# Attention and FP4 feed-forward block on one core: the head's transfers laid out anew, early work reordered, late statistics and their root moved into the batch loop

## The chip, the cores and the metric

The kernel runs on one core of a Trainium2 chip. The metric is the device time of one execution in microseconds (us), the median of several runs. The profile is of one further execution; its own span and its own time stand beside the median below.

The engines are PE (TensorE, matrix products), DVE (VectorE), ACT (ScalarE), POOL (GpSimd) and SP (SyncE, which here only issues transfers). Each runs its own instructions in order, and semaphores tie them together.

## What is computed

Sixteen batches of 512 tokens with 128 features; per batch:

```python
xn = layernorm(x)                                   # over the 128 features
q, k, v = xn @ Wq.T + bq, xn @ Wk.T + bk, xn @ Wv.T + bv   # 16 heads of 8; 4 heads of k and v
q, k = rope(q), rope(k)                             # t * cos + rotate_half(t) * sin
probs = softmax(q k^T / sqrt(8))                    # over the 512 keys
attn = (probs v) @ Wo.T + bo
gate, up = fp4(xn) @ fp4(w_gate).T, fp4(xn) @ fp4(w_up).T   # FF = 352
ffn = fp4(silu(gate) * up) @ fp4(w_down).T          # fp4: blocks of 16, scale = max|.|/6, round
out = x + attn + ffn
```

## The kernel before

Everything is one hand-written program per engine; no scheduler orders it. The batches run through a software pipeline. Step i of `iterate` (i from -2 to 16) works on several batches at once, by the letters that `stages(i)` gives: "A" normalises batch i+2 and makes its q, k and v; "B" computes the scores of batch i+1 only for their row maxima; "C" is the attention of batch i; "F" its feed-forward; "O" the output of batch i-1. "S" marks step -2, in which nothing but A of batch 0 runs, and "W" step -1, in which the quantised feed-forward weights are transposed and used for the first time. A step has 32 slots (`SLOTS`), and the table `UNITS` says in which slot a small product (a "unit") is done.

The **head** is what comes before the first score product: step -2, the functions `prepare`, and the start of step -1. In it
- SP loads x of batch 0, the identity, nine small weight and table tensors (all on the semaphore `s_w`) and the feed-forward weights `wf`; ACT issues the loads of the other 15 batches of x;
- DVE takes the layer norm statistics (`statistics`: a BN_STATS and a BN_AGGR per tile of 128 tokens, 4 tiles per batch). Batch 0 comes first. Sixteen tiles lie between the units of step -2 (`BETWEEN`), the other 44 in DVE's `prepare`. ACT takes one square root for batch 0 (`deviation`) and one for all the rest, DVE inverts them;
- PE makes xnT, k, q, qrot and v of batch 0; DVE adds bias and rope factors (`take`);
- q and k are each split into three bf16 parts whose sum is the f32 number (`split`, on POOL: kp and qp), stored to the scratch tensors `k_scr` and `q_scr` in HBM (`store_k`, `store_q`), and loaded back (`load_k`, `load_q`) so that K and Q hold 9 groups of 8 rows, one for each pair of parts: 72 rows of contraction. K comes in two halves of three DMAs each, Q in four groups of four heads. The DMAs of Q, K and q_scr begin, in their access patterns, with a dimension of 3, 3 and 4;
- `wf` is quantised: DVE takes block maxima and scales, POOL divides, DVE forms the rounding constant (`exponent`, `magic`), POOL adds and subtracts it and multiplies back (three tensor_tensor instructions over 1120 elements in POOL's `prepare`).

In step -1 DVE takes 32 maxima of 2 score tiles each (`maximum`), PE makes 64 score products into a ring of four PSUM banks (`NS`), so a score waits for a maximum two places back (`s_max`). In the full steps PE also makes the transposed scores (`scoresT`), the context products and the feed-forward, ACT the exponentials.

SP's queue in a step holds, in this order: gathers, the maxima rows (`load_max`), `store_k`, `store_q`, `load_q`, `load_k` and the output. Each DMA waits on SP for its own semaphores, and all that is behind it waits too.

## Time and profile before

| | us |
|---|---|
| median of 3 runs | 1072.78 (1072.47 to 1073.1) |
| profiled execution, its own time | 1071.6 |
| span of the profiled execution | 1069.8 |
| PE busy in the span | 1003.3 (94%) |
| DVE busy | 867.7 (81%) |
| ACT busy | 698.3 (65%) |
| POOL busy | 614.8 (57%) |

The span runs from the first to the last instruction of the trace. The profiled execution took 1.8 us more than its span, and the median of the runs stands 3.0 us over the span. Durations below come from this one execution. A matmul's end is modelled, so start-to-start distances tell more of PE than its durations. A full step takes 61.50 us; step -1 begins its scores at 38.1 us, and the last step's output ends the span.

### The profile page before, as it was taken

How to read it: one execution, taken by the hardware profiler on the slowest of the kernel's cores; microseconds unless marked ns; L12 is line 12 of the kernel's file. 1: busy time of each engine (PE TensorE's matmuls, PEld its weight loads, DVE VectorE, ACT ScalarE, POOL GpSimd, SP SyncE). 2: the span in 40 equal slices, each digit the busy share in tenths (PEclk: the TensorE clock that was granted, in tenths of full speed). 3: DMA queues.
4: the chain of work that ended last, by engine and by line, in shares of the span. 5: the costliest groups of instructions: out<-in, count | busy, mean ns of one | idle time of the engine just before them, and what ended most of it. 6: DMA issues, size and time to landing. Idle time of an engine off the chain costs nothing.

```text
span 1069.8 us, 16807 instructions
## 1 busy us (share of the span) xinstructions
PE 1003.3 (94%) x5705; PEld 385.6 (36%) x5705; DVE 867.7 (81%) x1209; ACT 698.3 (65%) x1369; POOL 614.8 (57%) x913
## 2 busy tenths in 40 slices
PE   2379999999999999999999999999999999999996
PEld 1123333434343343434334343434334343433333
DVE  5997989887888889788897978888898878888530
ACT  0006686676767767676777767677766767677693
POOL 5351847557483855647484664748375574845462
PEclk9977999999999999999999999999999999999999
DMA  6110111101111111101111110111111111110000
GB/s 229 62 43 34 45 39 39 55 28 54 34 57 40 41 47 31 55 30 56 42 48 40 36 57 28 50 44 55 38 38 53 29 54 34 56 40 2 12 13 32
DMA packets 36808, 48.58 MB, mean 45 GB/s; under 512 B 16497, under 2 KB 23410, under 8 KB 36722
## 3 DMA queue, kind: packets, MB, share of 16 engines
q1 hardware_dynamic: 34562, 43.56, 12.0%
q10 hardware_dynamic: 2160, 3.93, 1.0%
q8 instruction: 46, 0.75, 0.3%
q14 instruction: 40, 0.33, 0.1%
HBM read 33.59 MB, written 12.58 MB: 43 GB/s over the span
## 4 chain that ended last, share of the span: by engine, by line
PE 79%; DVE 12%; issue 2%; DMA 2%; ACT 2%; SPq 1%; POOL 1%; POOLq 0%; DVEq 0%
PE cps L542 21%; PE scT L530 18%; PE sc L517 18%; DVE negm L742 8%; PE misc L484 6%; PE misc L506 4%; PE misc L492 2%; PE misc L456 2%; PE misc L497 2%; DVE gt L772 1%; PE sc L530 1%; ACT probs L647 1%; PE misc L458 1%; PE misc L471 1%; PE misc L447 1%
## 5 line engine op out<-in xcount | busy, mean ns | idle before, releaser
L742 DVE TENSOR_REDUCE negm<-sc 128x2 f32<-128x1024 f32 x512 | 605.6, 1212 | 127.8 <-PE sc L517 125.6
L647 ACT ACTIVATE probs<-scT 128x512 f32<-128x512 f32 x960 | 521.5, 595 | 230.3 <-PE scT L530 225.6
L517 PE MATMUL sc<-K,Q 72*128 72x512 bf16 x1024 | 358.3, 393 | 37.4 <-DVE negm L742 19.3
L530 PE MATMUL scT<-Q,K 75*128 75x512 bf16 x960 | 366.8, 384 | 2.5 <-ACT probs L647 2.5
L542 PE MATMUL cps<-probs,V 128*32 128x512 f32 x2048 | 275.1, 609 | 0.5 <-ACT probs L647 0.5
L530 PEld LDWEIGHTS scT<-Q,K 75*128 75x128 bf16 x960 | 94.5, 98 | 243.7 <-ACT probs L647 175.3
L938 POOL TENSOR_TENSOR hh<-gt,up 128x352 f32<-128x352 f32 x64 | 59.5, 930 | 167.6 <-ACT up L631 106.0
L517 PEld LDWEIGHTS sc<-K,Q 72*128 72x128 bf16 x1024 | 99.4, 99 | 143.3 <-DVE negm L742 56.1
L927 POOL TENSOR_TENSOR hh<-hh,hmag 128x704 f32<-128x704 f32 x32 | 53.7, 1680 | 84.8 <-DVE hmag L703 84.8
L923 POOL TENSOR_TENSOR hh<-hh,hst 128x704 f32<-128x704 f32 x32 | 44.3, 1385 | 60.9 <-DVE hst L799 60.9
L542 PEld LDWEIGHTS cps<-probs,V 128*32 128x32 f32 x2048 | 40.4, 108 | 90.5 <-ACT probs L647 58.3
L506 PEld LDWEIGHTS misc<-wdT,hT 128*128 128x128 f32 (+1 forms) x384 | 47.7, 192 | 26.6 <-ACT hT L635 13.5
L929 POOL TENSOR_TENSOR hh<-hh,hmag 128x704 f32<-128x704 f32 x32 | 53.5, 1673 | 2.5
L506 PE MATMUL misc<-wdT,hT 128*128 128x128 f32 (+1 forms) x384 | 53.5, 283 | 0.7 <-ACT hT L635 0.7
L772 DVE SCALAR_TENSOR_TENSOR gt<-th,gs 128x352 f32<-128x352 f32 x64 | 42.2, 659 | 8.8 <-ACT th L640 8.8
L484 PE MATMUL misc<-wgT,xqT 128*128 128x352 f32 x128 | 49.0, 464 | 0.0
L484 PE MATMUL misc<-wuT,xqT 128*128 128x352 f32 x128 | 48.4, 459 | 0.0
L619 ACT COPY mrow<-misc 48x128 bf16<-48x128 bf16 x64 | 16.5, 258 | 45.8 <-PE misc L447 33.8
L931 POOL TENSOR_TENSOR hh<-hh,hst 128x704 f32<-128x704 f32 x32 | 44.5, 1391 | 2.5
L898 POOL TENSOR_TENSOR qs<-qs,qp 128x512 f32<-128x512 f32 x32 | 37.7, 1177 | 2.7
L647 ACT ACTIVATE probs<-sc 128x512 f32<-128x512 f32 x64 | 33.2, 602 | 6.5 <-PE sc L530 6.5
L893 POOL TENSOR_SCALAR qp<-qs 128x512 bf16<-128x512 f32 x48 | 32.6, 679 | 4.2
(111 smaller groups left out, 1023.0 us busy)
## 6 DMA issues: line engine op xcount, KB each, us to landing
Q<-q_scr SPq DMA_DIRECT2D x64, 288.0 KB
q_scr<-qp SPq DMA_DIRECT2D x48, 128.0 KB
K<-k_scr SPq DMA_DIRECT2D x96, 48.0 KB
rep<-d_scr SPq DMA_DIRECT2D x16, 256.0 KB, 3.2
out<-ob SPq DMA_DIRECT2D x16, 256.0 KB, 2.0
x_all<-x ACTq DMA_DIRECT2D x15, 256.0 KB, 7.4
k_scr<-kp SPq DMA_DIRECT2D x48, 32.0 KB
Q<-mrow SPq DMA_DIRECT2D x64, 12.0 KB
```

Of the source, the lines that this page charges most:

```text
L484: return nc.tensor.matmul(misc[:, 0:FF], xqT[:, k * P:k * P + P], (wgT if kind == "gate" else wuT)[:, :], start=True, stop=True)
L506: nc.tensor.matmul(misc[:, t * P:t * P + P], hT[0:n, c, t * P:t * P + P], wdT[0:n, c, :], start=c == 0 and t == 0, stop=False)
L517: nc.tensor.matmul(sc[:, q % NS, :], Q[0:KC, par, h, t * P:t * P + P], K[0:KC, par, h // GH, :], start=True, stop=True).then_inc(s_sc, 1)
L530: nc.tensor.matmul(transposed(b, e), K[0:KM, par, g, c * P:c * P + P], Q[0:KM, par, GH * g + j, :], start=True, stop=True).then_inc(s_scT, 1)
L542: last = nc.tensor.matmul(cps[32 * j:32 * j + 32, :], V[:, par, c, g, :], probs[:, (4 * m + j) % NP, :], start=m % 8 == 0, stop=m % 8 == 7 ...
L647: nc.scalar.activation(probs[:, e % NP, :], transposed(b, e), ACT.Exp, scale=SCALE).then_inc(s_exp, 1)
L742: nc.vector.tensor_reduce(negm[:, g, col:col + 2], sc[:, q % NS:q % NS + 2, :], AX.X, ALU.max, negate=True).then_inc(s_max, 1)
L772: nc.vector.scalar_tensor_tensor(gt[:, k % 2, :], th[:, k % 2, :], 1.0, gs[:, k % 2, :], ALU.add, ALU.mult).then_inc(s_u, 1)
L927: nc.gpsimd.tensor_tensor(v, v, mag, ALU.add).then_inc(s_t, 1)
L929: nc.gpsimd.tensor_tensor(v, v, mag, ALU.subtract).then_inc(s_t, 1)
L931: nc.gpsimd.tensor_tensor(blocks(v), blocks(v), each(st[:, 1, :]), ALU.mult).then_inc(s_q, 1)
L938: nc.gpsimd.tensor_tensor(hh[:, par, k, :], gt[:, k % 2, :], up[:, k % 2, :], ALU.mult).then_inc(s_h, 1)
```

## The change

- **x.** SP loads batch 0, the identity, the three tensors of k (their own semaphore `s_wk`), the other six, then x of batches 1 to 5 (`EARLY` = 6), and the x of batches 6 to 15 only after all of batch 0's Q and K (`load_rest`). ACT issues one DMA alone, `wf`, as its first instruction.
- **Q, K, q.** `q_scr` is stored in four DMAs (one for each group of heads, all three parts in each, with its own semaphore `s_qw[g]`) and no longer in three (one for each part). The leading dimension of the source of a Q load is 24 (it was 3), that of a K load 8 (it was 3), that of a q store 32 (it was 4). In step -2 both halves of K are loaded ahead of the q stores.
- **q of batch 0** is added and split on DVE (`split_first_q`); from batch 1 on it stays on POOL.
- **wf.** DVE's maxima and scales come right after batch 0 is normalised, POOL's first product ahead of `split_k`, DVE's rounding constant between k and q; POOL's other three products follow in POOL's prepare step, as before.
- **Statistics** are in three groups (`GROUPS`): batch 0; batches 1 to 5, of which batch 1 lies between q and qrot and batches 2 to 5 (16 tiles) in `prepare`; and batches 6 to 15 (40 tiles), two tiles in each of seven slots (`STAT_SLOTS`) of the steps 0, 1 and 2. The root of the last group is not taken on ACT but on DVE: 16 instructions over 128x40 (four of them reciprocals), one per slot from slot 6 on of step 3 (`root_step`).
- PE and DVE no longer wait for POOL's memsets in the head (`s_ones`).

```diff
@@ constants
-FIRST, REST = slice(0, TT), slice(TT, NB * TT)
-BETWEEN, SOME = ("xnT", "k", "q", "qrot"), 4
+EARLY = 6
+GROUPS = (slice(0, TT), slice(TT, EARLY * TT), slice(EARLY * TT, NB * TT))
+STAT_SLOTS = (4, 9, 19, 21, 23, 26, 30)
+ROOT_BATCH = 3
+ROOT_FIRST, ROOT_STEPS = 6, 16
@@ SP
-            lead = [[0, 3], [step, n]] if inner is None else [[step, n], [0, inner]]
-            return bass.AP(tensor=scr.tensor, offset=offset, ap=lead + [[1, width]])
+            return bass.AP(tensor=scr.tensor, offset=offset, ap=[[step, n], [0, times], [1, width]])
-            for dst, src in ((wkk, wkkT), (bks, bk2), (rk, rope_k), (wq, wqT), (wqr, wqrT), (bqs, bq2),
-                             (rq, rope_q), (wv, wvT), (bv, bv_rows)):
+            for dst, src in ((wkk, wkkT), (bks, bk2), (rk, rope_k)):
+                sp.dma_start(dst[:], src).then_inc(s_wk, 16)
+            for dst, src in ((wq, wqT), (wqr, wqrT), (bqs, bq2), (rq, rope_q), (wv, wvT), (bv, bv_rows)):
                 sp.dma_start(dst[:], src).then_inc(s_w, 16)
-            sp.dma_start(wf[:], w_ffn).then_inc(s_wf, 16)
+            load_x(sp, 1)
+            for b in range(2, EARLY):
+                load_x(sp, b)
@@ load_k
-                                 repeated(k_scr, j * 32 * S + 2 * half * S, HD, KV * S, 2 * S)
+                                 bass.AP(tensor=k_scr.tensor, offset=2 * half * S,
+                                         ap=[[KV * S, HD], [32 * S, 3], [1, 2 * S]])
@@ store_q
-            def store_q(b, j):
-                sp.wait_ge(s_qp, 3 * b + j + 1)
-                sp.dma_start(q_scr[:, j, :, :], qp[:, j, :]).then_inc(s_qw, 16)
+            def store_q(b, g):
+                sp.wait_ge(s_qp, 3 * b + 3)
+                sp.dma_start(q_scr[g, :, :, :].rearrange("j r s -> r j s"),
+                             qp[32 * g:32 * g + 32, :, :]).then_inc(s_qw[g], 16)
@@ DVE
+            def split_first_q():
+                dve.wait_ge(taken["qrot"], 1)
+                nc.vector.tensor_tensor(qs[:, :], qc[:, :], qs[:, :], ALU.add).then_inc(s_qadd0, 1)
+                dve.wait_ge(s_qadd0, 1)
+                for j in range(3):
+                    nc.vector.tensor_scalar(qp[:, j, :], qs[:, :], 1.0, 0.0,
+                                            ALU.mult, ALU.add).then_inc(s_qp, 1)
+                    if j < 2:
+                        dve.wait_ge(s_qp, j + 1)
+                        nc.vector.tensor_tensor(qs[:, :], qs[:, :], qp[:, j, :],
+                                                ALU.subtract).then_inc(s_qr1, 1)
+                        dve.wait_ge(s_qr1, j + 1)
...
+                    if 0 <= i < ROOT_BATCH and n in STAT_SLOTS:
+                        first = EARLY * TT + 2 * (len(STAT_SLOTS) * i + STAT_SLOTS.index(n))
+                        statistics(range(first, min(first + 2, NB * TT)))
+                    if i == ROOT_BATCH and 0 <= n - ROOT_FIRST < ROOT_STEPS:
+                        root_step(n - ROOT_FIRST)
```

On SP, from the first store of k of batch 0 to the first store of batch 1 (k_scr and q_scr are the scratch tensors, kp and qp the bf16 parts). First the rows of before, then those of the change:

```order
L363 DMA k_scr<-kp 4x32x128 x3
L359 DMA q_scr<-qp 4x32x512 x3
L372 DMA Q<-q_scr 72x1x2048
L353 DMA K<-k_scr 24x1x1024 x3
L372 DMA Q<-q_scr 72x1x2048 x3
...
L375 DMA k_scr<-kp 4x32x128 x3
L363 DMA K<-k_scr 24x1x1024 x6
L370 DMA q_scr<-qp 32x3x512 x4
L383 DMA Q<-q_scr 72x1x2048 x4
L325 DMA x_all<-x 128x512 x10
```

All six K loads now stand ahead of the q stores, and the ten late x loads behind the last Q load.

On DVE, the end of the head, from k of batch 0 (kk) to the first maxima (negm); before, then the change:

```order
L711 TENSOR_REDUCE wst<-probs 128x70
...
L678 BN_STATS probs<-x_all 128x6 x44
L681 BN_AGGR mv_all<-probs 128x2 x44
L699 TENSOR_SCALAR probs<-probs 128x1120
L703 TENSOR_SCALAR probs<-probs 128x1120
...
L741 TENSOR_SCALAR probs<-probs 128x1120
L745 TENSOR_SCALAR probs<-probs 128x1120
L800 SCALAR_TENSOR_TENSOR qc<-misc,bqs,rq 128x512
...
L832 TENSOR_TENSOR qs<-qc,qs 128x512
L835 TENSOR_SCALAR qp<-qs 128x512
L839 TENSOR_TENSOR qs<-qs,qp 128x512
```

The rounding constant of wf (L741, L745; probs holds wf at that time) moved from behind the statistics to between k and q, and the split of q (L832 to L839) is new here.

On POOL, from the split of k (kres, kp) on; before, then the change:

```order
L898 TENSOR_TENSOR kres<-kres,kp 128x128
L893 TENSOR_SCALAR kp<-kres 128x128
L910 TENSOR_TENSOR qs<-qc,qs 128x512
L893 TENSOR_SCALAR qp<-qs 128x512
...
L1028 TENSOR_TENSOR probs<-probs,wst 128x1120
L1031 TENSOR_TENSOR probs<-probs 128x1120
...
L1099 TENSOR_TENSOR probs<-probs,wst 128x1120
L989 TENSOR_TENSOR kres<-kk 128x128
...
L1105 TENSOR_TENSOR probs<-probs 128x1120
L1107 TENSOR_TENSOR probs<-probs 128x1120
L1109 TENSOR_TENSOR probs<-probs,wst 128x1120
```

The split of q is gone from the head, the first product of wf (L1099) stands ahead of k, and the three others (L1105 to L1109) directly behind it.

## Rows read from the trace of the kernel before

**Rows 1.** Stretches: length, busy PE, PEld, DVE, ACT, POOL, clock, DMA share, GB/s.
```profile
0.00:15.00 15.00, 1.35 (x12) 1.00 (x16) 2.87 (x16) 2.46 (x4) 5.94 (x13) 1.00 0.88 304
32.00:38.00 6.00, 0.00 (x0) 0.00 (x0) 5.56 (x52) 0.35 (x1) 0.76 (x1) 1.00 0.19 78
240.90:302.40 61.50, 60.81 (x357) 23.72 (x357) 52.62 (x68) 43.47 (x86) 37.55 (x57) 1.00 0.13 43
```
**Rows 2.** The chain in order of time, head and step -1: start, us, what.
```profile
6.16 8.45 DMA bv<-bv_rows
...
15.82 2.02 PE misc L456 x2
...
26.28 3.25 DMA q_scr<-qp
...
31.86 6.11 DMA K<-k_scr
...
41.58 3.67 DVE xn L728 x4
```
**Rows 3.** The timeline of the head: start, us, engine, line, operation, idle before.
```profile
8.28 0.58 ACT L622 COPY xnT<-misc 128x512 f32<-128x512 f32 x1 [2.63 <-PE misc L452]
...
14.74 1.08 PE L465 MATMUL scT<-xnT,wkk 128*32 128x128 f32 x16 [6.50 <-DMA bv<-bv_rows]
...
16.64 0.45 POOL L917 TENSOR_TENSOR kres<-kk 128x128 f32<-128x128 f32 x1 [10.00 <-DVE kk L760]
...
18.98 0.30 POOL L893 TENSOR_SCALAR kp<-kres 128x128 bf16<-128x128 f32 x1
...
21.47 1.31 DVE L711 TENSOR_REDUCE wst<-probs 128x70 f32<-128x1120 f32 x1
...
22.46 1.15 POOL L898 TENSOR_TENSOR qs<-qs,qp 128x512 f32<-128x512 f32 x1
22.82 0.85 DVE L693 TENSOR_SCALAR wst<-wst 128x70 f32<-128x70 f32 x1
23.59 0.18 DVE L694 TENSOR_SCALAR wst<-wst 128x70 f32<-128x70 f32 x1
...
24.31 8.54 DVE L678 BATCH_NORM_STATS2 probs<-x_all 128x6 f32<-128x128 f32 x44
...
32.77 2.99 DVE L681 BATCH_NORM_AGGREGATE mv_all<-probs 128x2 f32<-128x6 f32 x44
35.67 0.71 DVE L699 TENSOR_SCALAR probs<-probs 128x1120 uint32<-128x1120 uint32 x1
...
39.85 2.54 POOL L1033 TENSOR_TENSOR probs<-probs 128x1120 f32<-128x1120 f32 x1
...
42.48 2.10 POOL L1035 TENSOR_TENSOR probs<-probs,wst 128x1120 f32<-128x1120 f32 x1
```
**Rows 4.** One instruction of DVE in the stretch 42 to 43 us, columns as above.
```profile
42.41 2.25 DVE L728 TENSOR_SCALAR xn<-x_all,mv_all,rstd_all 128x128 f32<-128x128 f32 x1
```
**Rows 5.** The timeline of SP's DMA issues in the head.
```profile
29.55 0.78 SPq L372 DMA_DIRECT2D Q<-q_scr  x1
30.38 2.16 SPq L353 DMA_DIRECT2D K<-k_scr  x3
```
**Rows 6.** The page's part 6: KB of one, us from issue to landing.
```profile
rep<-d_scr SPq DMA_DIRECT2D x16, 256.0 KB, 3.2
```
**Rows 7.** DVE in a full step (timeline, 241 to 303 us).
```profile
272.64 1.11 DVE L728 TENSOR_SCALAR xn<-x_all,mv_all,rstd_all 128x128 f32<-128x128 f32 x4
...
283.87 0.35 DVE L818 RECIPROCAL xst<-xst 128x32 f32<-128x32 f32 x1
...
288.49 0.75 DVE L752 SCALAR_TENSOR_TENSOR qc<-misc,bqs,rq 128x512 f32<-128x512 f32 x1 [0.42 <-PE misc L456]
```
**Rows 8.** PE in a full step (timeline, 286 to 308 us).
```profile
305.70 0.39 PE L517 MATMUL sc<-K,Q 72*128 72x512 bf16 x1 [0.52 <-DVE negm L742]
```
**Rows 9.** The chain in the second half of step 0.
```profile
131.82 2.35 DVE negm L742 x2
```

More of the change, by code:

```diff
@@ L235, in block_kernel @@
         s_mp = sem("m_parts_ready")
-        s_qw = sem("q_parts_stored")
+        s_qw = [sem(f"q_parts_stored{g}") for g in range(KV)]
         s_kw = sem("k_parts_stored")
@@ L419, in body, with load_rest @@
                     load_q(i + 2, par, 3)
-                    load_k(i + 2, par, 1)
-            iterate(sp, body)
+                    if "S" not in st:
+                        load_k(i + 2, par, 1)
+            def load_rest():
+                for b in range(EARLY, NB):
+                    load_x(sp, b)
+            iterate(sp, body, load_rest)
             sp.wait_ge(s_out, 16 * NB)
@@ L583, in _, with deviation @@
         def _(act):
+            act.dma_start(wf[:], w_ffn).then_inc(s_wf, 16)
             act.wait_ge(s_set, 1)
             nc.scalar.activation(warm[:, :], eps[:, :], ACT.Sqrt, bias=eps[:, 0:1])
-            for b in range(1, 8):
-                load_x(act, b)
-            def deviation(group, tiles):
+            def deviation(group):
+                tiles = GROUPS[group]
                 act.wait_ge(s_mv, group + 1)
@@ L671, in _, with statistics @@
             nc.vector.memset(eps[:], EPS).then_inc(s_set, 1)
-            def statistics(tiles, group):
+            def statistics(tiles):
                 for t in tiles:
@@ L681, in statistics, with root_step, invert_deviation @@
                     last = nc.vector.bn_aggr(mv_all[:, t, :], bstat[:, t, :])
-                if group is not None:
-                    last.then_inc(s_mv, 1)
-            def invert_deviation(group, tiles):
+                    if t + 1 in [g.stop for g in GROUPS]:
+                        last.then_inc(s_mv, 1)
+            def root_step(k):
+                late = GROUPS[2]
+                v, r, s = var[:, :], root[:, :], std_all[:, late]
+                if k:
+                    dve.wait_ge(s_root, k)
+                else:
+                    dve.wait_ge(s_mv, 3)
+                if k == 0:
+                    ins = nc.vector.tensor_scalar(v, mv_all[:, late, 1], 1.0, EPS, ALU.mult, ALU.add)
+                elif k == 1:
+                    ins = nc.vector.tensor_scalar(r.bitcast(U32), v.bitcast(U32), 1, 0,
+                                                  ALU.logical_shift_right, ALU.bitwise_or)
+                elif k == 2:
+                    ins = nc.vector.tensor_scalar(s, r, ROOT, 0.0, ALU.mult, ALU.add)
+                elif k == ROOT_STEPS - 1:
+                    ins = nc.vector.reciprocal(rstd_all[:, late], s)
+                elif k % 4 == 3:
+                    ins = nc.vector.reciprocal(r, s)
+                elif k % 4 == 0:
+                    ins = nc.vector.tensor_tensor(r, r, v, ALU.mult)
+                elif k % 4 == 1:
+                    ins = nc.vector.tensor_tensor(s, r, s, ALU.add)
+                else:
+                    ins = nc.vector.tensor_scalar(s, s, 0.5, 0.0, ALU.mult, ALU.add)
+                ins.then_inc(s_root, 1)
+            def invert_deviation(group):
+                tiles = GROUPS[group]
                 dve.wait_ge(s_std, group + 1)
@@ L716, in prepare, with weight_magic @@
                 nc.vector.reciprocal(wst[:, 3, :], wst[:, 2, :]).then_inc(s_wq, 1)
-                statistics(range(REST.start + SOME * len(BETWEEN), NB * TT), 1)
+            def weight_magic():
                 dve.wait_ge(s_wq, 4)
@@ L721, in prepare @@
                 magic(wmag[:, :]).then_inc(s_wq, 1)
-                invert_deviation(1, REST)
+            def prepare():
+                statistics(range(2 * TT, EARLY * TT))
+                invert_deviation(1)
             def normalise(b, par):
@@ L846, in body @@
                     if "S" in st and n == 3:
-                        dve.wait_ge(s_w, 16 * 9)
-                        dve.wait_ge(s_ones, 7)
-                    if "S" in st and n in us and us[n][0] in BETWEEN:
-                        first = REST.start + SOME * BETWEEN.index(us[n][0])
-                        statistics(range(first, first + SOME), None)
+                        weight_scales()
+                        dve.wait_ge(s_wk, 16 * 3)
+                    if "S" in st and n in us and us[n][0] == "k":
+                        weight_magic()
+                        dve.wait_ge(s_w, 16 * 6)
+                    if "S" in st and n in us and us[n][0] == "q":
+                        statistics(range(TT, 2 * TT))
+                    if "S" in st and n in us and us[n][0] == "qrot":
+                        split_first_q()
+                    if 0 <= i < ROOT_BATCH and n in STAT_SLOTS:
[3 more added lines that the diff above has]
+                        root_step(n - ROOT_FIRST)
                     if n == 2 and "A" in st:
@@ L911, in split_q @@
                 pool.wait_ge(s_qadd0, b + 1)
-                gate(pool, s_qw, 3 * 16 * b)
+                for g in range(KV):
+                    gate(pool, s_qw[g], 16 * b)
                 split(qs[:, :], qs[:, :], lambda j: qp[:, j, :], s_qr1, b, s_qp)
@@ L1001, in body @@
                     quotient_h(i, 0, par)
-                if "A" in st:
+                if "A" in st and "S" not in st:
                     split_q(i + 2)
```

57 lines of the change are left out of this document (30 added, 27 removed).

## The prediction, made before the changed kernel was run

> **What bounds the kernel now.** I read the stretches first. A full step of 61.50 us has PE busy for 60.81 and DVE for 52.62 [rows 1]: the steps from 179 us on are PE's, and nothing in the change shortens PE's work there. The head is another matter: until 38.1 us PE has made only the few products of batch 0. So the gain must come from the head, and the bill, if there is one, from what moves into the steps.
>
> The chain in order of time [rows 2] gives the head in five pieces. k's product starts at 14.74 though xnT was copied by 8.86 [rows 3]: the wait is for the last of nine loads on one semaphore (bv, 8.45 us from issue to landing). Then q and qrot on PE, the add and split of q on POOL up to 26.3, the q store until 29.55, and the Q and K loads until 37.97 (the last K DMA alone is in the chain for 6.11). The stretch 32 to 38 shows what those loads do: 78 GB/s at a DMA share of 0.19, which is 3 of 16 engines [rows 1]. Behind the first score the chain is DVE's: maxima, and 3.67 us for normalising batch 1 [rows 2], work that takes 1.11 us in a full step [rows 7].
>
> **The head, worked through.** xnT is there at 8.9, as before.
>
> *k and the weights.* Ahead of bv there are now some 1.8 MB (x of batch 0, the weights, and wf on ACT's queue) where seven batches of x stood. At the 304 GB/s of the first 15 us [rows 1] that is 5.9 us, so all small weights are there by 8 to 9. k's product runs 8.9 to 10.0 (1.08), q's 10.0 to 12.0 (2.02), qrot's to 14.
>
> *DVE and POOL up to the split.* wf's maxima (1.31), two small scales (0.18 each) and a reciprocal, put at 0.6, run from 7.0 to 9.4. POOL's product with the reciprocals costs what its twin does, 2.10, and ends at 11.5; k's split, 2.64 from 16.64 to 19.28 before [rows 3], stands behind it. DVE forms the rounding constant meanwhile (0.71 and about as much again) and both engines slow each other a little: constant at 13.5, k's parts at 14.5 to 15.2. Then DVE takes q (0.75 [rows 7]), makes four statistics (0.26 a tile by 8.54 plus 2.99 for 44 [rows 3], with releases 1.3) and takes qrot: the split of q can begin at 16.2.
>
> *The split of q on DVE* is three two-input instructions and three one-input ones over 512 elements. By 0.71 for 1120 elements at the one-input form [rows 3] the latter cost 0.4; the former, one element a cycle like the other two-input ones, I put at 0.65: 3.2 us. But POOL runs its three products over wf (2.54, 2.54, 2.10) just then, from 15.2 on. What such a product does to DVE stands in three places. A scale of 70 elements took 0.85 instead of 0.18, and ended as POOL's 1.15 us subtraction begun at 22.46 did. An xn instruction begun at 42.41 took 2.25 us [rows 4], until 44.6, when POOL's L1035 (42.48, 2.10) ended; the one before it had waited for L1033 [rows 3]. So DVE waits for the whole POOL instruction, gets one of its own in, and POOL's next, ready at that moment, goes ahead of DVE's second. Laid over the new order: add of q waits to 17.7, done 18.3; POOL 18.3 to 20.8; first part 21.2; POOL to 23.3; the other four 25.3. I take q's parts at **25.3**, one us before the old 26.3 and not six.
>
 By it the maxima would lose nothing to the added POOL work, and the q split would lose all that I charge; where a reader expects only the 3.2 us of work, the sum would be 5.9 us better in this term, before the queue below.
>
> *Store and load.* SP issues the four q stores (an issue by the K row is 0.72: 2.16 for three [rows 5]) from 25.3 to 28.2. A store took 3.25 from issue to the end of the wait [rows 2], so the first group is there when SP is free. Load of Q group 0: issued 28.2. Its landing is not in the trace in the new layout. Bounds: the old one, 29.55 to 37.97 for Q and half of K together, of which Q alone is 295 KB at 78 GB/s, 3.8 us, and a latency of 2.3, which is rep's 3.2 less 262 KB at 304 GB/s: 6.1; and the nearest transfer whose leading dimension is 16, that same rep, 256 KB in 3.2 us [rows 6]. The new leading dimension is 24, so I take 3.4 and keep 6.1 as the other end. K needs no place here: its parts are stored by 18.4, and its six loads issued by 22.7 lie under the q split. First score at **31.6** instead of 38.1: 6.5 us. DVE is free in time: v's bias, 16 statistics (4.2) and the root on ACT end near 30.6.
>
> The Trainium skill ("DMA: Bandwidth & Descriptors", how many engines) says that a DMA runs on the largest number up to 16 that divides the slowest dimensions of both sides: 3 for the old Q load, as the share of 0.19 shows, 12 for the new one. An estimate by it: 295 KB at four times 78 GB/s is 0.9 us plus the page's 2 us, 2.9 in all, which would add 0.5 us to the gain.
>
> *Step -1.* The four POOL products end near 23, before DVE normalises batch 1: 3.67 becomes 1.11 at most, a gain of **2.6**. The rest of the step is DVE's maxima and unchanged. Ten x loads now pass SP between the Q loads and batch 1's stores; at 0.7 each SP is done by 39, and k of batch 1 comes later than that. Head and step -1 together: **9.1**.
>
> **The steps.** *Statistics*: two tiles cost 0.52 and a release, 0.6. Seven such places in each of the steps 0 to 2, 12.6 us of DVE (12 really, as 20 pairs do). PE hides most: DVE waits for PE ahead of many maxima. Two places aren't covered. Slot 9 is followed by q's take, which waits only 0.42 [rows 7], and from there DVE runs without a gap to the maximum for which PE waits 0.52 at 305.70 [rows 8]; what exceeds 0.42 reaches PE: 0.2 to 0.3 a step. In the second half of step 0 there is no output work, PE is faster, and DVE's maxima from 131.82 on are in the chain [rows 9]: slot 23 falls in it whole, slot 21 with a rest, 0.7. Sum 3 x 0.25 + 0.7 = **1.5**.
>
> *The root*: 12 instructions at the 0.18 of a small scale [rows 3] and four reciprocals at 0.35 [rows 7] and releases, 4 us over 16 slots. The slots 6 to 10 have 0.42 of cover for 1.1; the seven of slots 11 to 17 lie in the stretch without a gap, 1.7; slots 18 to 21 are covered. That is 2.4, and POOL works all that time, so that some of the ten exposed instructions wait for it as above: 0.6 more. **3.0**, with ends 1 (only the gapless slots, minus overlap) and 5.
>
> *Stores of q in full steps* wait for the third part, and four pass SP ahead of a load_max: it is one us later for scores that come some 13 us on. Faster Q and K loads are hidden there. Both nothing; if that cover were gone, 1 us a step.
>
> **Sum**: 1069.8 - 9.1 + 4.5 = 1065.2 as the span; with the 3.0 by which the median stands over it, **1068.2**.
>
> **Rivals.** *(a) DVE gets its split through* (POOL's products begin later or DVE is never behind them). Then q's parts are there at 19.5, but SP still has K loads until 22.7 and then four stores: Q goes out at 25.6, first score 29.0. Gain 9.1 + 2.6, minus 4.5: 1065.6. For it: POOL's start hangs on k's split; against: it needs DVE to be a us earlier or more, and rows 4. *(b) The loads are no faster* (not what the change says): Q lands 6.1 after issue, first score 34.3, gain 6.4, net 1.9: 1070.9. Against it: rep. *(c) The other side: DVE becomes the bound in steps 0 to 3.* Place: the maxima behind each added statistic or root step; price 12.6 + 4 = 16.6 if none is covered. It decides once more than 9.1 of them, 55%, come through to PE: then slower, with 75% near 1076. For it: DVE is busy for 52.62 of 61.50 and would be for 56.8; against: PE still waits for it only 0.52 a step. *(d) Between*: root and statistics cost 7 to 9, a wash, 1071 to 1073. *(e)* K, q and statistics all fare as forecast, but the steps cost only 2: 1065.7, the near side of (a).
>
> **How the numbers follow.** Forecast 45%, (a) and (e) together 25%, (b) 8%, (d) 14%, (c) 8%. The measurement can tell 0.2% (2.1 us) from no change: faster is below 1070.6. The forecast's own spread (1066 to 1070.5), (a), (e) and half of (b) lie there: 75%. Same: half of (b) and most of (d), 17%. Slower 8%. The range goes from (a) with the small bill and the quick load, 11.7 - 2 + 0.5 below 1072.8, so 1062.6, taken to 1062.3, to the worse end of (d), 1072.8.
>
> **What would show it.** The new profile should have k's product near 9 (weights first), wf's maxima near 7, DVE's split instructions with durations of 2 us and more beside POOL's products and the last ending near 25, the Q load issued near 28, first score near 31.6, a DMA share above 0.5 while Q lands, and xn of batch 1 in 1.1. The step with the root should be 2 to 4 us over 61.50, steps 0 to 2 less than one over theirs. It is wrong if the split takes 3.3 us, if the first score isn't between 28 and 34, or if steps 0 to 3 together grow by over 6.

## The result, and the profile after

The changed kernel takes 1066.78 us (median of 4 runs, 1064.41 to 1067.76) where the kernel before takes 1072.62 on the same chip (4 runs, 1071.79 to 1073.1): a ratio of 0.9944 with an interval of 0.9928 to 0.996, 5.8 us faster. The forecast was 1068.2. The profiled execution of the changed kernel was its slowest, 1067.76 us with a span of 1066.0; the reason is the clock of TensorE in that execution, as shown below.

The chain of the head in order of time, in parts (start, us, what):

```profile
0.74 4.75 DMA x_all<-x
...
10.70 2.11 POOL probs L1099
...
28.30 3.69 DMA Q<-q_scr
...
35.53 1.03 DVE xn L776 x4
```

The wait for bv (8.45 in [rows 2]) is gone from the chain. The Q load takes 3.69 us, and K is no longer in the chain. The normalisation of batch 1 takes what a full step takes [rows 7], not 3.67. New in the chain are x of batch 0 and the first of POOL's products over wf (probs holds wf).

The timeline of the head of the changed kernel (start, us, engine, line, operation, idle before), which answers to [rows 3] and [rows 5]:

```profile
5.51 0.87 DVE L692 BATCH_NORM_STATS2 bstat<-x_all 128x6 f32<-128x128 f32 x4 [4.65 <-DMA x_all<-x]
...
10.26 1.08 PE L483 MATMUL scT<-xnT,wkk 128*32 128x128 f32 x16 [0.68 <-ACT xnT L636]
...
16.13 2.54 POOL L1105 TENSOR_TENSOR probs<-probs 128x1120 f32<-128x1120 f32 x1
...
16.98 2.24 DVE L832 TENSOR_TENSOR qs<-qc,qs 128x512 f32<-128x512 f32 x1
18.24 4.15 SPq L363 DMA_DIRECT2D K<-k_scr  x6
...
18.75 2.87 POOL L1107 TENSOR_TENSOR probs<-probs 128x1120 f32<-128x1120 f32 x1
...
19.25 2.65 DVE L835 TENSOR_SCALAR qp<-qs 128x512 bf16<-128x512 f32 x1
...
21.70 2.16 POOL L1109 TENSOR_TENSOR probs<-probs,wst 128x1120 f32<-128x1120 f32 x1
...
21.94 2.46 DVE L839 TENSOR_TENSOR qs<-qs,qp 128x512 f32<-128x512 f32 x1
...
24.44 0.43 DVE L835 TENSOR_SCALAR qp<-qs 128x512 bf16<-128x512 f32 x1
24.90 0.69 DVE L839 TENSOR_TENSOR qs<-qs,qp 128x512 f32<-128x512 f32 x1
25.62 0.43 DVE L835 TENSOR_SCALAR qp<-qs 128x512 bf16<-128x512 f32 x1
26.08 1.98 SPq L370 DMA_DIRECT2D q_scr<-qp  x4
28.30 3.20 SPq L383 DMA_DIRECT2D Q<-q_scr  x4
...
32.04 1.89 PE L535 MATMUL sc<-K,Q 72*128 72x512 bf16 x4 [16.27 <-DMA Q<-q_scr]
```

Read the DVE rows from 16.98 on against the POOL rows between them. The same operation (L835, 512 elements) takes 2.65 us at 19.25 and 0.43 at 24.44. L839 takes 2.46 and then 0.69. Each long one ends behind a POOL product, and by no more than the time that it takes undisturbed (16.13 + 2.54, 18.75 + 2.87, 21.70 + 2.16): 18.67 and 19.22, 21.62 and 21.90, 23.86 and 24.40 (POOL's end, then DVE's). DVE waits through POOL's product and then gets its own instruction in. Once POOL is through, the last three take 0.43, 0.69 and 0.43.

How far the 8.65 us that the head and step -1 win reach the end can be followed by one mark per step, DVE's copy of a context accumulator in slot 17. The timeline of DVE, first the kernel before (steps 0, 1, 3 and 4; the copy of step 2 stands at 240.34), then the change (steps 0 to 4):

```profile
121.96 0.68 DVE L786 COPY craw<-cps 128x512 f32<-128x512 f32 x1
...
178.85 0.68 DVE L786 COPY craw<-cps 128x512 f32<-128x512 f32 x1
...
301.84 0.68 DVE L786 COPY craw<-cps 128x512 f32<-128x512 f32 x1
...
363.32 0.68 DVE L786 COPY craw<-cps 128x512 f32<-128x512 f32 x1
```

```profile
116.08 0.68 DVE L848 COPY craw<-cps 128x512 f32<-128x512 f32 x1
...
173.84 0.68 DVE L848 COPY craw<-cps 128x512 f32<-128x512 f32 x1
...
235.34 0.68 DVE L848 COPY craw<-cps 128x512 f32<-128x512 f32 x1
...
298.80 0.68 DVE L848 COPY craw<-cps 128x512 f32<-128x512 f32 x1
...
360.46 0.68 DVE L848 COPY craw<-cps 128x512 f32<-128x512 f32 x1
```

| stretch | before | after | change |
|---|---|---|---|
| start to first score | 38.10 | 32.04 | -6.06 |
| to the first transposed score of step 0 | 46.83 | 44.24 | -2.59 |
| to the copy in step 0 | 37.03 | 39.80 | +2.77 |
| step 0 to 1 | 56.89 | 57.76 | +0.87 |
| step 1 to 2 | 61.49 | 61.50 | 0 |
| step 2 to 3 | 61.50 | 63.46 | +1.96 |
| step 3 to 4 | 61.48 | 61.66 | +0.18 |
| from there to the end of the span | 706.5 | 705.5 | -0.9 |

The sum is the span's 3.8. The last line has nothing to do with the loop: from DVE's last instruction to the end of the span, where only the last output is written, it is 3.6 us before and 2.5 after. The statistics cost 0.87 in all and the root 2.1.

The +2.77 in the third line is the clock. The granted clock has two levels, 2.4 GHz (1.00 in the profile) and 1.2 GHz (0.50). In the changed kernel it stands at 0.50 from 18 us on, comes back near 48.7 for ten microseconds, right behind the first q product of batch 1, is lost again after PE had waited 1.9 us for DVE's maxima (until 57.75), and comes back for good in step 0. A window over the stretch in which it was back (columns as in [rows 1]):

```profile
49.00:59.00 10.00, 6.46 (x32) 3.06 (x31) 9.97 (x11) 1.24 (x4) 6.78 (x11) 1.00 0.03 7
```

PE was as slow in step -1 of the kernel before: two score products take 1.03 us at 38.10 there and 1.04 at 32.04 here, against 0.43 once the clock is back. The clock column of before still says 1.00 up to 68.5 us, so it can't be read ahead of the first change that the trace records; the durations can.

The return for good came 7.6 us into step 0 in the execution shown of before, and 13.5 us into it in that of after. The chain shows it in the products themselves (a context group is four products in eight records; before and then after):

```profile
91.23 1.67 PE cps L542 x8
```

```profile
82.57 1.87 PE cps L560 x8
...
89.14 1.34 PE cps L560 x8
...
93.02 0.99 PE cps L560 x8
```

At full clock a group takes 0.99. After's second group still takes 1.34, and a window of 4 us around it stands at 0.50:

```profile
84.00:88.00 4.00, 4.00 (x13) 1.62 (x10) 1.71 (x3) 1.79 (x4) 0.00 (x0) 0.50 0.00 0
```

In ten of the twelve kernels below the third line measures 36.8 to 37.5, whether they hold late statistics or not (E1 has 37.69, E12 37.96). It follows the moment at which the clock is back: 7.1 us into step 0 in E4 with 36.77, 7.6 in before with 37.03, 9.1 in E1 with 37.69, 9.7 in E12 with 37.96, 13.5 in the changed kernel with 39.80. E4 and E7 are the changed kernel up to step 3 and have 36.77 and 37.13. So 2.77 belongs to this execution and not to the change. Without it the three terms give 6.06 + 2.59 - 3.0 = 5.65, and the medians differ by 5.84. How often an execution has the late return isn't known: one of each kernel was profiled.

### The profile page after: what moved, and what is told of

Read it like the earlier page. It is cut to its first block, busy times and chain, and to the rows that moved or that the text cites. A ratio compares the mean times of both kernels' runs of the same rounds, so it can differ in the third digit from the quotient of the medians.

```text
span 1066.0 us, 16927 instructions
## 1 busy us (share of the span) xinstructions
PE 1006.0 (94%) x5705; PEld 385.5 (36%) x5705; DVE 878.9 (82%) x1231; ACT 698.8 (66%) x1369; POOL 612.2 (57%) x907
## 4 chain that ended last, share of the span: by engine, by line
PE 78%; DVE 16%; ACT 2%; issue 2%; DMA 2%; POOL 0%; POOLq 0%; DVEq 0%; SPq 0%
PE cps L560 21%; PE scT L548 18%; PE sc L535 18%; DVE negm L790 9%; PE misc L502 6%; PE misc L524 4%; PE misc L510 2%; PE misc L515 2%; PE misc L474 2%; DVE gt L820 1%; PE sc L548 1%; PE misc L476 1%; ACT probs L661 1%; PE misc L489 1%; DVE craw L848 1%
## 5 line engine op out<-in xcount | busy, mean ns | idle before, releaser
L524 PEld LDWEIGHTS misc<-wdT,hT 128*128 128x128 f32 (+1 forms) x384 | 47.7, 192 | 26.6 <-ACT hT L649 13.5
L1003 POOL TENSOR_TENSOR hh<-hh,hst 128x704 f32<-128x704 f32 x32 | 44.6, 1393 | 2.5
L969 POOL TENSOR_TENSOR qs<-qs,qp 128x512 f32<-128x512 f32 x30 | 35.4, 1181 | 2.5
```

Of the source, the lines that this page charges most:

```text
L524: nc.tensor.matmul(misc[:, t * P:t * P + P], hT[0:n, c, t * P:t * P + P], wdT[0:n, c, :], start=c == 0 and t == 0, stop=False)
L1003: nc.gpsimd.tensor_tensor(blocks(v), blocks(v), each(st[:, 1, :]), ALU.mult).then_inc(s_q, 1)
```

## The experiments

All ratios are against runs of the kernel before on the same chip. "First score" is the start of PE's first score product (32.04 in the changed kernel). The changed kernel's own interval is 0.9928 to 0.996. Those of E3, E4, E5 and E10 overlap it, so against the changed kernel these four rest on their traces and not on their medians.

**E1. Does POOL block DVE's split?** POOL's other three products wait for the split of q. Nothing else changes.

```diff
             def round_weights():
                 pool.wait_ge(s_wq, 6)
+                pool.wait_ge(s_qp, 3)
```

> The changed kernel, with POOL's three products over wf (L1105 to L1109) held until DVE has made all three parts of batch 0's q. Theory, the two engines exclude each other there: the six DVE instructions take 3.3 us and not 9.1, so the last part is made near 20.3 instead of 26.0. SP is still issuing K loads until 22.4, then four stores, so Q goes out near 24.6 and the first score comes at 28.4 instead of 32.04: 3.6 us off the median, 1063.2. POOL's products then run 20 to 28, beside the statistics, which should not slow down (3.2 and 1.15 us as now). Rival, the split is slow of itself on DVE (its releases): last part still near 26, median unchanged. Rival, the added wait on POOL is paid later, when the weights are needed: the transposes in step -1 would wait; they come near 55, so I expect nothing.

Measured: 1061.97 us, ratio 0.9893 (0.9877 to 0.9909). Its timeline:

```profile
16.60 0.69 DVE L832 TENSOR_TENSOR qs<-qc,qs 128x512 f32<-128x512 f32 x1
...
17.84 4.15 SPq L363 DMA_DIRECT2D K<-k_scr  x6
...
19.70 0.43 DVE L835 TENSOR_SCALAR qp<-qs 128x512 bf16<-128x512 f32 x1
...
20.27 2.54 POOL L1106 TENSOR_TENSOR probs<-probs 128x1120 f32<-128x1120 f32 x1 [4.50 <-DVE qp L835]
...
22.03 1.88 SPq L370 DMA_DIRECT2D q_scr<-qp  x4
...
28.25 1.89 PE L535 MATMUL sc<-K,Q 72*128 72x512 bf16 x4 [13.12 <-DMA Q<-q_scr]
```

The six instructions take 3.5 us where they took 9.07. The parts are there at 20.1, but the stores start only at 22.03: SP is still issuing K loads, 4.15 us for six. That is the queue of rival (a). The first score gains 3.8, and the whole kernel 0.5% on the changed one. POOL's products, delayed by 4 us, are nowhere in the chain of step -1. That step is 0.46 longer than in the changed kernel (44.70 against 44.24), and in it the clock's brief return comes 3 us later after the first score.

**E2. Was the move to DVE worth anything?** The split of batch 0's q goes back to POOL, with all the rest of the change kept.

```diff
-                    if "S" in st and n in us and us[n][0] == "qrot":
-                        split_first_q()
...
-                if "A" in st and "S" not in st:
+                if "A" in st:
                     split_q(i + 2)
```

> The changed kernel with one part undone: q of batch 0 is added and split on POOL again, ahead of POOL's three products over wf. Theory: POOL starts at 17.0 and takes the 5.9 us it took before, last part near 22.9 against 26.0 now; Q load issued near 25.1, first score near 28.8, median 3.2 us below the changed kernel, 1063.6: the move of the split to DVE cost time by itself. Rival, the move is what brought the head's gain: then undoing it costs 2 us or more, 1069.

Measured: 1061.98 us, ratio 0.9893 (0.9876 to 0.9911), first score 28.67. POOL's split begins at 16.96 and ends at 22.8; its first instruction, the addition (L979), takes 1.26.

POOL needs 5.9 us for it, more than DVE's 3.5 alone, but less than DVE's 9.07 beside POOL's products. In the order of the changed kernel, the move itself loses 3.4 us of first score.

**E3. Is the layout what makes the Q load fast?** The leading dimensions of the Q and K loads are 3 again.

```diff
-            return bass.AP(tensor=scr.tensor, offset=offset, ap=[[step, n], [0, times], [1, width]])
+            lead = [[0, 3], [step, n]] if times == 3 else [[step, n], [0, times]]
+            return bass.AP(tensor=scr.tensor, offset=offset, ap=lead + [[1, width]])
...
-                                 bass.AP(tensor=k_scr.tensor, offset=2 * half * S,
-                                         ap=[[KV * S, HD], [32 * S, 3], [1, 2 * S]])
+                                 repeated(k_scr, j * 32 * S + 2 * half * S, HD, KV * S, 2 * S, 3)
```

> The changed kernel with the Q and K loads in the old layout (leading dimension 3 on both); the q stores keep the new one. Theory: a Q load then needs 3.8 us of transfer instead of about 1, so it lands 6.1 to 6.5 us after issue and not 3.7: first score near 34.6, median 1069.3 (2.5 slower). K is loaded under the split of q, so its slower transfer costs nothing, and full steps stay at 61.5. Rival, the layout does nothing for the head, the transfers being latency: first score stays at 32.0.

Measured: 1069.4 us, ratio 0.9963 (0.9951 to 0.9975). The Q load is issued at 28.47, and the first score starts 5.80 later, where the new layout takes 3.74:

```profile
34.27 1.89 PE L535 MATMUL sc<-K,Q 72*128 72x512 bf16 x4 [18.21 <-DMA Q<-q_scr]
```

From the issue of Q's load to the first score the layout is worth 2.1 us, of the head's 6.06; in the medians it would be 0.2%, which the intervals don't settle. I had put the old landing at 6.1. E3's DMA share from 30 to 34 us is 0.20 at 77 GB/s. In the changed kernel a window over the landing shows 0.61 and 184 GB/s, against 0.19 and 78 before [rows 1]:

```profile
28.30:32.00 3.70, 0.00 (x0) 0.00 (x0) 2.39 (x23) 0.31 (x1) 0.00 (x0) 0.50 0.61 184
```

**E4 and E7. Why does the root cost 2 us, and where would it cost none?** The 16 instructions of `root_step` move to other slots of step 3. E4 puts them where DVE waits for PE afterwards, from slot 19 on. E7 puts them where POOL is mostly idle.

```diff
-ROOT_FIRST, ROOT_STEPS = 6, 16
+ROOT_AT, ROOT_STEPS = {19: 4, 21: 3, 23: 1, 26: 7, 30: 1}, 16    # E4: slot: instructions
+ROOT_AT, ROOT_STEPS = {4: 2, 6: 4, 26: 8, 30: 2}, 16             # E7
```

> The changed kernel with the 16 root instructions moved from one per slot (slots 6 to 21 of step 3) to groups in slots 19, 21, 23, 26 and 30 of step 3 (4, 3, 1, 7, 1), where DVE waits for PE afterwards. Theory: the distance from DVE's maximum behind the context copy in step 2 (235.9) to that in step 3 (299.4), 63.46 now, falls to 61.5, and the step after keeps its 61.6 or grows by 0.2: median 1.8 us lower, 1065.0. Rival, the 2 us lost there come from the statistics of step 2: no change.

> The changed kernel with the root's 16 instructions in slots 4 (two), 6 (four), 26 (eight) and 30 (two) of step 3. In the run with the root in slots 19 to 30 the groups in slots 19 and 21 met POOL's instructions over hh and single ones took 0.9 to 1.6 us, while seven in slot 26 took 0.2 to 0.4 each beside an idle POOL. Theory, the price of the root is meeting POOL, not the slot's cover alone: now no root instruction lasts over 0.5, and the steps 2 to 3 and 3 to 4 are 61.5 and 61.7 instead of 63.46 and 61.66: 1.8 us below the changed kernel, 1065.0. Rival, sixteen more instructions cost about 2 us wherever they stand: unchanged.

Measured: E4 1065.92 us, ratio 0.994 (0.9921 to 0.9958); step 3 to 4 takes 64.07 and the others 61.50. So the root costs 2.57, no less than in the changed kernel, and my expectation missed. The reason stands in its rows:

```profile
299.20 0.17 DVE L708 TENSOR_SCALAR var<-mv_all 128x40 f32<-128x40 f32 x1
299.23 1.69 POOL L1001 TENSOR_TENSOR hh<-hh,hmag 128x704 f32<-128x704 f32 x1
299.41 1.55 DVE L710 TENSOR_SCALAR root<-var 128x40 uint32<-128x40 uint32 x1
```

An instruction worth 0.17 takes 1.55, to the end of a POOL instruction that had begun just before it, and another one 1.17 (305.15, beside POOL's L1050). That DVE waits for PE behind a slot was not enough.

E7: 1062.44 us, ratio 0.9898 (0.9877 to 0.992). The copies of steps 1 to 5 stand 61.50 apart each, so the root costs nothing. Fifteen of its 16 instructions take 0.40 or less. One still met POOL (L1003, from 319.31 to 320.99), and that wait was covered:

```profile
311.90 0.40 DVE L717 RECIPROCAL root<-std_all 128x40 f32<-128x40 f32 x1
...
320.26 0.77 DVE L723 TENSOR_SCALAR std_all<-std_all 128x40 f32<-128x40 f32 x1
```

By the ratios E7 is 4.9 us better than the changed kernel, more than the root's 2.1. The profiled executions differ by the clock as well: by 2.7 in the third line and by 1.6 near the end of the loop (below). That the medians differ for the same reason is likely and not shown.

In the changed kernel itself no root instruction takes more than 1.01, and part of the price is paid by an instruction that isn't the root's:

```profile
277.85 0.18 DVE L710 TENSOR_SCALAR root<-var 128x40 uint32<-128x40 uint32 x1
...
278.69 0.94 POOL L1010 TENSOR_TENSOR hh<-gt,up 128x352 f32<-128x352 f32 x1 [5.51 <-ACT up L645]
278.75 0.92 DVE L736 TENSOR_SCALAR xst<-xst 128x32 f32<-128x32 f32 x1
```

In E4, where no root instruction stands at this place, L736 starts 0.03 ahead of POOL's product (276.17 and 276.20) and takes 0.17. Here the root instruction of slot 7 has pushed it just behind POOL's start, and it takes 0.92. Counted from the copy in slot 1 of step 3, DVE takes q (L800) 0.83 us later than E4 does, and reaches the copy in slot 17 1.96 later. For the other 1.13 plain added work and waits for POOL lie side by side in the rows (L723 0.51, L719 0.46 and L721 0.52, instead of 0.17 to 0.20), and no run separates them.

**E9. What do the late statistics bring?** `EARLY` is the number of batches: all 60 tiles of batches 1 to 15 are taken in the head, and ACT takes their root.

> The changed kernel with one part undone: the statistics of all batches are taken in the head again, their root on ACT, and all x is loaded behind the weights. Theory: 40 more tiles at 0.26 are 10.4 us of DVE ahead of the first maximum; 2.1 of them fit into DVE's wait for the first score, so the first maximum comes at 41.5 instead of 33.2. Steps 0 to 3 give back what the late statistics and the root cost, 3 us. Median 5.2 us above the changed kernel, 1072.0. Rival, the head is bound by Q's transfers and the statistics were hidden anyway: no loss in the head, and the steps' 3 us are gained: 1063.8.

Measured: 1070.97 us, ratio 0.9982 (0.9971 to 0.9992). PE's first score comes at 31.91, as in the changed kernel, but DVE starts its first maximum 8.4 us later than there (33.18):

```profile
41.56 2.35 DVE L788 TENSOR_REDUCE negm<-sc 128x2 f32<-128x1024 f32 x2
```

Steps 0 to 3 are then those of before again (56.88, 61.48, 61.50, 61.50). The late statistics take 8.4 us from the time before step 0 and give 3.0 back, 5.4 by the trace. By the ratios they are worth 0.4%, 4.1 us, most of what the change brings in all. The parts don't add up one by one: with all statistics in the head the first maximum waits for DVE, and a faster Q load would be worth nothing there.

**E5 and E10. What delays x of batch 0?** Its load takes 4.75 here, and its statistics start at 5.51 where before they started at 4.16. ACT's first instruction is now the load of wf (560 KB), issued at 0.73, when SP issues x (0.74). E5 issues wf only after ACT's first activation. E10 moves x of batches 1 to 5 to ACT's queue behind wf, to see whether it matters that SP's weights share with more.

```diff
-            act.dma_start(wf[:], w_ffn).then_inc(s_wf, 16)
             act.wait_ge(s_set, 1)
-            nc.scalar.activation(warm[:, :], eps[:, :], ACT.Sqrt, bias=eps[:, 0:1])
+            nc.scalar.activation(warm[:, :], eps[:, :], ACT.Sqrt, bias=eps[:, 0:1]).then_inc(s_warm, 1)
+            act.wait_ge(s_warm, 1)
+            act.dma_start(wf[:], w_ffn).then_inc(s_wf, 16)
```

> The changed kernel with wf's load issued by ACT only after its first activation (about 2.8 us) instead of as its first instruction. Theory: x of batch 0 landed at 5.49 instead of 4.14 because wf's 560 KB shared the DMA engines with it; now it lands near 4.2, batch 0 is normalised by 7.1, wf lands near 7.4, so the chain through wf's maxima and POOL's first product is 1.0 us earlier, first score near 31.0, median 1.0 below the changed kernel: 1065.8. Rival, the later wf takes the place: it lands after 8.4 and DVE waits for it, no gain.

> The changed kernel with x of batches 1 to 5 issued by ACT right behind wf, and not by SP behind the last weight. Theory: 1.3 MB more share the DMA engines with x of batch 0, wf and the weights at about 380 GB/s, so these land up to 3 us later; x of batch 0 and wf's maxima are first in the chain. First score 1 to 3 us later than 32.04, median 1 to 3 above the changed kernel, 1068 to 1070. Rival, the loads queue behind wf in ACT's own rings and delay nothing: unchanged.

Measured: E5 1064.23 us, ratio 0.9918 (0.9899 to 0.9938). wf is issued at 2.36, x's statistics start 2.05 us earlier and the first score 1.5 us earlier:

```profile
3.46 0.88 DVE L694 BATCH_NORM_STATS2 bstat<-x_all 128x6 f32<-128x128 f32 x4 [2.59 <-DMA x_all<-x]
...
30.54 1.89 PE L536 MATMUL sc<-K,Q 72*128 72x512 bf16 x4 [15.81 <-DMA Q<-q_scr]
```

E10: 1066.18 us, ratio 0.9935 (0.9922 to 0.9947), first score 32.15. PE waits 0.72 for bv ahead of q's product, and that is hidden. I had expected 1 to 3 us of loss; there is none to see, and x's statistics even start 0.4 earlier (5.13). One large transfer issued together with the first one that is needed costs, five more behind it, beside the weights, don't.

**E8. SP's queue.** E1, with the second half of K behind the Q loads of groups 0 and 1 (the diff is against E1).

```diff
                         load_k(0, 0, 0)
-                        load_k(0, 0, 1)
...
                     load_q(i + 2, par, 1)
+                    if "S" in st:
+                        load_k(0, 0, 1)
```

> As the run in which POOL's products wait for DVE's split, and besides the second half of K is loaded behind Q groups 0 and 1 instead of ahead of the q stores. Theory: in that run q's parts were ready at 20.1 but SP issued K loads until 22.0; now it is free at 20.1, Q goes out near 22.2 and the first score comes near 26.3 instead of 28.25, 2.0 us off its 1061.97: 1060.0. Rival, DVE becomes the bound first (its statistics and the inverse of the deviation end near 25.2): no loss as long as that is before 27.4.

Measured: 1061.08 us, ratio 0.9886 (0.9866 to 0.9906), first score 26.84. The queue is worth 1.4 us of first score over E1, though q's parts come 0.4 later in this execution (20.56, not 20.13). By the ratios that is 0.8 us, and the two intervals overlap, so there it is not settled.

**E6 and E12. Can the clock be had earlier?** With more work on PE in step -1 the clock might come back before step 0. E6 adds 28 bf16 products of 72 rows, two in each of the slots 18 to 31 of step -1. E12 is E11 (below) with f32 products of 128 rows. Its text below says three, but its edit adds one in each slot from 26 on, and the trace holds six. Both write to a buffer that nobody reads at that time. The edit of E6:

```diff
                     for what, k in ORDER if "B" in st else LAST_ORDER:
+                        if what == "T" and "W" in st and n >= SLOTS // 2 + 2:
+                            pe.wait_ge(s_wTc, 3)
+                            nc.tensor.matmul(scT[:, k % 2, :], K[0:KC, 0, 0, 0:P],
+                                             Q[0:KC, 0, 0, :], start=True, stop=True)
```

> The changed kernel with 28 added score-sized products in step -1 (slots 18 to 30, four per two slots, into the two PSUM banks of the transposed scores, whose content is overwritten; nothing of the output changes). Theory: PE runs at 1.2 GHz for the first 13 us of step 0 because DVE's maxima left it idle before; the fillers keep it at 2.4, so from the start of step 0 to the context copy in slot 17 it takes 35 us, not 39.8. Against it, while the clock is still low the fillers make step -1 up to 2 us longer. Net 3 to 4 us below the changed kernel: 1063. Rival, the clock isn't what makes step 0 long (the statistics in it are): no gain, and the fillers cost 1 to 2.

> The combined kernel with three added f32 products of 128x512 late in step -1 (slots 26, 28, 30), into a bank that is overwritten. In all runs so far the clock came back in the first or second context product of step 0 (f32), and 28 bf16 fillers of 72 rows did not bring it back. Theory: f32 products ahead of step 0 bring the clock back before it, so step 0 starts at 2.4 GHz: 3 us off, less 1 to 2 for the products themselves, 1056. Rival, the return doesn't follow the kind of product: the fillers cost 1 to 3 us, 1060.

Measured: E6 1073.92 us, ratio 1.0004 (0.9991 to 1.0018). E12 1061.99 us, ratio 0.9878 (0.9855 to 0.9901), its six runs from 1055.0 to 1066.8. Both expectations missed. Windows of E6 (start and end, length, busy PE, PEld, DVE, ACT, POOL, clock, DMA share, GB/s):

```profile
60.00:76.00 16.00, 16.00 (x40) 5.79 (x39) 11.03 (x9) 0.26 (x1) 3.80 (x8) 0.50 0.27 78
76.00:92.00 16.00, 16.00 (x45) 5.92 (x43) 10.72 (x12) 6.45 (x11) 1.64 (x9) 0.50 0.10 29
92.00:100.00 8.00, 8.00 (x44) 2.90 (x44) 5.76 (x9) 6.26 (x13) 1.94 (x6) 0.99 0.01 4
```

PE was busy without a gap for 32 us and stayed at 0.50. The fillers, at half clock, only pushed step 0 back, from 76.28 to 83.80. The clock came back right behind the first group of context products, 8.3 us into the step. E12's six fillers did no better: they take 0.85 each, step 0 begins 5.1 us later than in E11, and the clock comes back 9.7 us into it.

**E11. The parts that helped, together:** E8, E5 and E7.

> All that helped, in one kernel: POOL's products wait for DVE's split, q stores ahead of K's second half, wf issued behind ACT's first activation, and the root in slots 4, 6, 26 and 30. Theory, the gains add: 1061.1 of the run with the stores moved, less 1.5 for wf, less 2.0 for the root: 1057.6; first score near 25.3; steps 2 to 4 at 61.5. Rival, DVE's statistics, which end near 24, or the low clock in step 0 take part of it: 1059 to 1060.

Measured: **1056.51 us** (1054.72 to 1056.88), ratio 0.9841 (0.9826 to 0.9856). That is 1.6% under the kernel before and 1.0% under the changed one. The expectation was 1057.6. The first score came at 26.50 and not 25.3: q's parts are there at 19.25, but from the first store to the first score it takes 7.2 us, where the changed kernel takes 5.96.

```profile
19.27 1.77 SPq L371 DMA_DIRECT2D q_scr<-qp  x4
...
26.50 1.89 PE L537 MATMUL sc<-K,Q 72*128 72x512 bf16 x4 [11.99 <-DMA Q<-q_scr]
```

Q's load is issued 3.0 after the first store (2.2 there) and lands in 4.2 (3.7 there). Why both are slower was not found: x of the batches 1 to 5 had landed before, and no experiment takes up the rest. In E8, with the same queue, it is 6.3 from store to score.

| | first score | step 0 begins | from there to the copy in step 0 | ratio |
|---|---|---|---|---|
| before | 38.10 | 84.93 | 37.03 | 1 |
| changed | 32.04 | 76.28 | 39.80 | 0.9944 |
| E1 POOL after the split | 28.25 | 72.95 | 37.69 | 0.9893 |
| E2 split on POOL | 28.67 | 73.36 | 37.51 | 0.9893 |
| E3 old layout | 34.27 | 78.67 | 37.35 | 0.9963 |
| E7 root beside idle POOL | 32.02 | 76.40 | 37.13 | 0.9898 |
| E8 K's second half late | 26.84 | 71.23 | 37.32 | 0.9886 |
| E11 together | 26.50 | 70.90 | 37.02 | 0.9841 |

No run puts the loads of x and the weights back into their old order. That k's product starts 4.5 us earlier by it (10.26, not 14.74) is read from the chain alone.

## Why the prediction was right, and where its terms were off

*What bounds it.* Right: the gain is all in the head and in step -1, and the steps of 61.50 are untouched.

*k's product near 9.* It came at 10.26, 1.4 us late. The weights were there: it waits 0.68, for ACT's xnT and no longer for bv. The step that failed is "xnT is there at 8.9, as before": it was there at 10.21, since x of batch 0 now shares the DMA engines with wf. E5 shows it, taking 2.05 us off the start of the statistics and 1.5 off the first score. I had put wf on ACT's queue into the sum for the weights, and not beside the one transfer that everything hangs on.

*q's parts at 25.3.* They came at 26.05, 0.75 late by a start 0.8 late (16.98, not 16.2). The split took 9.07 us against 9.1 forecast, and E1 shows the cause. The forecast rested on three rows of the kernel before [rows 3, 4] in which POOL's next ready instruction goes ahead of DVE's second, and that is what the six rows show. The Trainium skill ("SBUF — State Buffer", Who interferes with whom, on the shared port pair) states the lock. The trace agrees, and adds the order in which the two take turns. Together they made 5.6 us here (9.07 less E1's 3.5). Rival (a), the split without contention, is what E1 built: first score at 28.25 against my 29.0, held by K's loads on SP as I had said.

*Store and load.* The store until the issue of Q: 2.2 us against the 2.9 that I charged (four issues are 1.98, 0.5 each, not 0.72). Landing 3.69 against 3.4, between my bounds. So 0.3 of the late start was made good here: first score 32.04 against 31.6, and a gain of 6.06 against 6.5. By the Trainium skill ("DMA: Bandwidth & Descriptors", how many engines) an estimate of 2.9 for the landing stood beside it. The measured 3.69 is longer, while E3 agrees with the rule's direction: 5.80 to the first score and a share of 0.20 with a leading 3, against 3.74 and 0.61 with a leading 24.

*Step -1*: 2.59 against 2.6. The first xn instructions of batch 1 take 1.03 in the chain, free of POOL, as forecast.

*Statistics*: 0.87 in all against 1.5. The step that failed is "3 x 0.25 for slot 9": step 1 to 2 has two tiles there and takes 61.50. Their 0.48 and 0.30 are covered ahead of the maximum. Step 0 itself cost 0.87, where its 0.7 and one slot of 0.25 were charged. Rival (c), DVE as the bound, is refuted with it.

*The root*: 2.1 against 3.0. By place the forecast was 0.7 for the slots 6 to 10, 1.7 for 11 to 17, nothing for 18 to 21, and 0.6 for POOL. Measured against E4 it was 0.83 up to q, 1.13 more up to the copy in slot 17, and 0.18 behind it (61.66 against 61.48). The step that failed is what POOL's 0.6 was charged on. I let only exposed root instructions wait, and the largest single item ahead of q is a wait of 0.75 of the kernel's own L736, behind a slot that I had priced by its cover. What I called covered was not safe either: E4 stands outside the stretch without a gap and pays 2.57, by waits for POOL of up to 1.4, and E7 pays nothing. That the total came out within 1 us is in part luck.

*The sum.* I charged 4.5 to the steps, and 3.0 was paid. Head and step -1 gave 8.65 against 9.1. So the span would be 5.65 shorter, and 1069.8 - 5.65 + 3.0 = 1067.15, against 1066.78 measured. That the forecast of 1068.2 is only 1.4 off owes something to luck, as 0.45 too much gain stood against 1.5 too much cost, and the profiled execution hides the sum: its span is only 3.8 shorter, since the clock came back late.

*Left open.* What brings the clock back. In every execution seen here it came back for good between the start of the first and the end of the second group of context products of step 0. It had come back once before, in step -1, near the first f32 products of batch 1 (at 43.2 us in E7, at 57.9 in E9; in the kernel before only the durations show it), and was lost again after 3.4 to 10.6 us. The third line differs by 3.0 us with the moment of the return, and the four runs spread by 3.4. E6 and E12 show that neither unbroken work of PE nor six f32 products before step 0 suffice. A second such place is near the end of the loop, in the first half of step 14. The distance of the two copies there (slots 1 and 17) is 31.8 to 31.9 in the kernel before, the changed one, E4 and E9, 30.26 in E1, E2, E3, E6, E7, E8, E10 and E11, and 32.85 in E5 and E12. A window of the changed kernel there reads:

```profile
960.00:965.00 5.00, 5.00 (x19) 1.43 (x18) 2.51 (x4) 2.80 (x6) 0.00 (x0) 0.66 0.00 0
```

The same kernel may well fall on either side in another execution; that was not tried.

## What to carry to other kernels

Price work that moves to a faster engine with what its neighbour runs at that moment: the split that DVE does in 3.5 us took 9.07 beside POOL and would have been quicker left on POOL (5.9). For short DVE instructions look for slots in which POOL is idle too, and see whether they push the next instruction of DVE behind the start of one of POOL's; the same 16 instructions cost 2.6 us, 2.1 or nothing. In a head that is one long chain, a bulk load should be issued behind the chain's first transfer (1.6 us were enough in E5), and on a queue that issues in order what is needed last (here the second half of K) goes last.

## What the runs showed of the hardware that was not expected

- A 128x40 instruction of DVE that takes 0.18 us alone (changed kernel, 277.85) took 1.55 when it met a POOL tensor_tensor of 1.69 us (E4).
- A load of 560 KB issued on another queue at the same time made a transfer of 256 KB take 4.75 us and start its reader at 5.51 instead of 3.46 (E5). With five loads of x behind it, PE waited 0.72 us for the last weight (E10).
- TensorE, busy for 32 us on end with bf16 products of 72 rows and some f32 work, stayed at a granted clock of 0.50, the lower of its two levels (E6). A group of four context products took 1.87 us at that level and 0.99 at the full one (changed kernel).
- The issue of a DMA on SP took 0.4 to 0.9 us each, depending on the transfer: 0.43 for most loads of x or a weight, 2.64 for three k stores, 1.98 for four q stores, 4.15 for six K loads, 3.20 for four Q loads. The queue of issues was worth 1.4 us of first score by itself (E8).
